# Building a chunk's edge one-hot with four VectorE instructions of two tiles in place of one of eight

### Which function is being tuned?

```python
# layer 0, edge attention            # layer 1, dot attention, twice, 4 heads
e  = leaky_relu([h_src, h_dst, ef] @ W_attn)      # e = (ft[src] * ft[dst]).sum(-1) / 4
ex = exp(e - segment_max(e, dst)[dst])
z  = segment_sum(ex / segment_sum(ex, dst)[dst] * m, dst)

# layer 2, spline, twice
Z   = einsum('ni,kio->nko', x, W)
msg = (1 - frac) * Z[src, 0] + frac * Z[src, 1]
out = segment_sum(msg, dst) / max(count, 1) + x @ lw + b

# layer 3
h_prime = segment_sum(h[src] * edge_weight[src], dst)      # with self loops
```

### What does the change do?

The one VectorE comparison that fills a `hot` buffer for eight tiles becomes four comparisons of two tiles (128x256) each, in a row on the same engine. The last of them signals `hot_rdy`.

```diff
             def one_hot_edges(k0, j):
 
                 v.wait_ge(b_free, t_b.next())
-                V.tensor_tensor(hot[:, j % 2, :].rearrange("p (s n) -> p s n", n=P),
-                                iotaF[:, :].unsqueeze(1).to_broadcast([P, CH, P]),
-                                relC[:, ds(k0, CH)].unsqueeze(2).to_broadcast([P, CH, P]),
-                                ALU.is_equal).then_inc(hot_rdy, 1)
+                for r in range(0, CH, 2):
+                    ins = V.tensor_tensor(hot[:, j % 2, r * P:(r + 2) * P].rearrange("p (s n) -> p s n", n=P),
+                                          iotaF[:, :].unsqueeze(1).to_broadcast([P, 2, P]),
+                                          relC[:, ds(k0 + r, 2)].unsqueeze(2).to_broadcast([P, 2, P]),
+                                          ALU.is_equal)
+                ins.then_inc(hot_rdy, 1)
```

### Where does the old version spend its time?

The page is one execution under the profiler, slowest core; times in us unless marked ns, Lnnn a source line. Parts: engine busy times, 40 slices in busy tenths (PEclk is TensorE's granted clock), DMA queues, the critical chain, the costliest instruction groups (busy, mean ns, idle before and its releaser), DMA issues.

```text
span 15013.8 us, 155978 instructions
## 1 busy us (share of the span) xinstructions
PE 8143.6 (54%) x36062; PEld 7485.6 (50%) x36063; DVE 5527.0 (37%) x10201; ACT 988.4 (7%) x2824; POOL 11103.7 (74%) x9743
## 2 busy tenths in 40 slices
PE   3988886666666566666433333433333444444442
PEld 3777776566656556666433333333333444444442
DVE  2333333444445344444422222322222333333333
ACT  1111111000000000000000000000000000000000
POOL 4777773777776677777477777577777588888885
PEclk5555555555555555555555555555555555555555
DMA  4333331122221222222111111111111344444444
GB/s 135 70 70 74 77 77 37 43 50 50 49 48 35 50 47 46 46 46 48 41 50 50 50 50 50 47 50 50 50 50 50 57 68 70 68 69 69 68 70 109
DMA packets 950561, 874.97 MB, mean 58 GB/s; under 512 B 565876, under 2 KB 686786, under 8 KB 946364
## 3 DMA queue, kind: packets, MB, share of 16 engines
q0 software_dynamic: 492512, 427.63, 17.8%
q1 hardware_dynamic: 457947, 446.42, 10.3%
HBM read 778.23 MB, written 95.05 MB: 58 GB/s over the span
## 4 chain that ended last, share of the span: by engine, by line
POOL 68%; issue 21%; PE 4%; DMA 3%; DVE 2%; SPq 0%; POOLq 0%; ACT 0%; DVEq 0%; ACTq 0%
POOL ring L524 39%; POOL sums L542 14%; POOL linN L524 11%; POOL hN L524 3%; DMA sums<-ring,idxb 2%; PE acc L742 2%; PE acc L716 1%; PE acc L709 0%; DMA big<-sums 0%; PE acc L778 0%; PE acc L783 0%; DMA relrow<-rel_d 0%; POOL big L511 0%; DVE hN L1362 0%; PE acc L732 0%
## 5 line engine op out<-in xcount | busy, mean ns | idle before, releaser
L524 POOL DMA_INDIRECT ring<-tab,idxb x5728 | 6195.4, 1082 | 2434.0 <-issue 1744.1
L742 PE MATMUL acc<-msg,hot 128*128 128x65 f32 (+1 forms) x16160 | 3429.9, 408 | 2879.6 <-DVE msg L1261 2840.1
L742 PEld LDWEIGHTS acc<-msg,hot 128*128 128x128 f32 x16160 | 3337.5, 319 | 2995.6 <-issue 2995.4
L542 POOL DMA_INDIRECT sums<-ring,idxb x1616 | 2588.9, 1602 | 603.8 <-issue 439.6
L524 POOL DMA_INDIRECT linN<-tab,idxb x1776 | 1728.0, 973 | 541.3 <-issue 541.3
L783 PE MATMUL acc<-dstN,hot 128*128 x6464 | 1452.0, 423 | 857.0 <-DVE hot L1094 856.1
L783 PEld LDWEIGHTS acc<-dstN,hot 128*128 128x128 f32 x6464 | 1400.8, 331 | 924.3 <-issue 923.6
L849 PE MATMUL acc<-dstN,hot 128*128 x3232 | 741.5, 424 | 1639.9 <-DVE hot L1094 1639.9
L849 PEld LDWEIGHTS acc<-dstN,hot 128*128 128x128 f32 x3232 | 704.7, 331 | 1676.7 <-issue 1676.7
L1100 DVE TENSOR_TENSOR hot<-iotaF,relC 128x1024 f32<-128x1024 f32 x1010 | 1234.1, 1222 | 675.9 <-PE acc L742 651.6
L1254 DVE TENSOR_TENSOR msg<-ring,invC 128x512 f32<-128x512 f32 x404 | 279.7, 692 | 3039.3 <-DMA ring<-tab,idxb 3039.3
(11 more groups left out here) (234 smaller groups left out, 5046.4 us busy)
## 6 DMA issues: line engine op xcount, KB each, us to landing
relrow<-rel_d SPq DMA_DIRECT2D x808, 256.0 KB
ring<-keyR_d SPq DMA_DIRECT2D x202, 512.0 KB, 4.7
ring<-tab,idxb POOLq DMA_INDIRECT x5728, 2.5
efs<-eft_dram SPq DMA_DIRECT2D x202, 256.0 KB
linN<-tab,idxb POOLq DMA_INDIRECT x1776
sums<-ring,idxb POOLq DMA_INDIRECT x1616, 3.2
sums<-linN SPq DMA_DIRECT2D x16, 1568.0 KB, 17.5
big<-sums SPq DMA_DIRECT2D x16, 1568.0 KB, 7.0
```

The costliest lines, as they stand in the source:

```text
L524: pool.indirect_dma_start(slot(kind, j)[:, r, :], None, table, bass.IndirectOffsetOnAxis(ap=idxb[:, j, r:r + 1], axis=0)).then_inc(g_row[j ...
L542: pool.indirect_dma_start(sums_d[j * CH + r], bass.IndirectOffsetOnAxis(ap=idxb[:, j, r:r + 1], axis=0), sums_out[:, j, r * D:(r + 1) * D] ...
L742: ins = T.matmul(accF[:, ds(at[r], cols)], hot[:, j % 2, r * P:(r + 1) * P], rhs(r), start=False, stop=False)
```

### What were the times without the change?

| | before |
|---|---|
| median of three runs | 15038.59 us |
| span of the profiled execution | 15013.8 us |
| busy: GpSimd, TensorE, VectorE | 74%, 54%, 37% |
| chain that ended last, by engine | GpSimd 68%, issue 21%, TensorE 4%, DMA 3%, VectorE 2% |
| gathers into `ring` (L524) | 5728, mean 1082 ns, 6195.4 us in all |
| gathers into `linN` (L524) | 1776, mean 973 ns |
| first and last one-hot of L1100 | at 372.2 us and 11686.1 us |

### What was expected?

The prediction took GpSimd's issue of gathers to bound the kernel where the change acts. From 15039 us it took 202 us for spline and 273 us for attention, about 14565 us, and predicted 14570 us, range 14380 to 15200 us.

### Did it help?

Faster: a run takes 2.8% less time than it did.

| | before | after |
|---|---|---|
| median of four runs each | 15044.16 us | 14617.35 us |
| ratio, 95% interval | | 0.9715 (0.9701 to 0.9729) |
| span of the profiled execution | 15013.8 us | 14610.1 us |
| first pass: start to the first matmul of L783 | 2579.8 us | 2545.5 us |
| two dot passes: from there to the first product of the spline passes | 4739.1 us | 4535.2 us |

The kernel is 2.85% faster. The stages give back 34, 204 and 167 us, 405 us together, against 404 us between the two spans. What comes behind them (3316 us before, 3318 us after) does not use the changed function and gives nothing.

What follows compares the result with a forecast made beforehand.

Steps and rivals of the forecast that it cites:

- Four comparisons cost VectorE 0.27 us more a chunk, and nobody waits for it: At the one-hot: four instructions of 256 take about 1.49 us, 0.27 us more; TensorE does not wait, as VectorE idles beforehand.
- Gathers get in between two comparisons in a row: At the split one-hot: a met gather waits only for the rest of one quarter, 0.1 to 0.3 us.
- Spline: 404 x 0.5 = 202 us less: In 404 spline chunks: GpSimd's wait of 0.61 us at the one-hot shrinks, saving 0.5 us each, 202 us.
- Attention: 606 x 0.45 = 273 us less: In 606 attention chunks: the 0.90 us wait shrinks, but freed gathers meet other comparisons and multiplies; about 273 us less.
- TensorE and VectorE have slack against it: Where the change acts: GpSimd's issue of gathers bounds the kernel, the last-ending chain being 68% GpSimd; the other engines have slack.
- The rival: At the one-hot: back-to-back comparisons let nobody in, met gathers wait 0.27 us longer, about 15250 us; slower by over 0.2%: 0.27.

### Why was the prediction right, and which step of it missed?

The prediction was 14570 us, the measured time 14617 us, inside the range of 14380 to 15200 us. The main cause of the gain is the one it named. GpSimd's issue of gathers bounds most of the kernel, and while VectorE compares two SBUF operands, a gather's issue stands still. One comparison of eight tiles held it for 0.90 us on average in dot attention and 0.61 us in the spline passes; with four of two tiles, 866 of the 888 gathers that asked before the last comparison were in by the next boundary between two of them. By the traces, gathers lost 743 us at this comparison before and 149 us after. With the comparison left in one piece and one of its inputs read from PSUM, the kernel took 14411 us, 0.9614 of its before, and gathers beside it took 0.94 us, what a gather takes beside an idle VectorE. With it in one piece and both inputs in SBUF, moved 0.2 us later by a small copy ahead of it, the kernel was 0.55% slower.

Point by point:

- **Four comparisons cost VectorE 0.27 us more a chunk, and nobody waits for it.** Nearly so: busy time at the line rose from 1234 to 1451 us, 0.21 us a chunk, and the group takes 1.43 us in place of 1.22. TensorE still set the pace of chunks in dot attention.
- **Gathers get in between two comparisons in a row.** It held. The prediction had taken it from one gather beside scans in a row, and saw an opposite one, a gather of 2.64 us that sat out the comparison and all four multiplies behind it; both kinds exist, and nothing ahead of the result told which of them comparisons would follow. It read the gather beside the scans as ending 0.81 us after the first scan's end. The first scan ran from 3627.54 to 3627.96 us and the gather ended at 3628.71 us, so it was 0.75 us, which still is the first boundary. Among the four short multiplies of the messages gathers often got in at no boundary before the end; in other kernels they did.
- **Spline: 404 x 0.5 = 202 us less.** Measured 167 us. The wait at the comparison fell from 610 to 143 ns, 0.47 us, but gathers now meet the products ahead of it for 29 us in place of 17, and the median gather of that run was 3 ns longer (3222 x 0.003 = 10 us).
- **Attention: 606 x 0.45 = 273 us less.** Measured 238 us, very unevenly: 204 us in the 404 chunks of dot attention, 0.50 us a chunk, and 34 us in the 202 chunks of the first pass, 0.17 us a chunk. The forecast of 0.45 us was too low for the one and far too high for the other, and that their mean, 0.39 us, came near it is in part luck. This is the step that failed, "TensorE and VectorE have slack against it": in the first pass gathers waited 102 us less (162 to 59 us), but TensorE, busy 1767 of 2000 us there, bounded the pass once GpSimd gave way, and two thirds of what GpSimd saved did not shorten it. With one input of the comparison in PSUM the gathers' extra time there fell further, to 28 us, and the pass still took 2549 us, against 2546 with the change. The sentence was read from shares over the whole span, and the first pass has its own.
- **The rival, that a row of comparisons shuts gathers out as one.** It did not hold for comparisons. Yet its mechanism shows elsewhere: with eight comparisons of one tile the kernel gained only 1.5%, since gathers that passed the comparisons at once arrived as the four multiplies began. In the dot passes 339 gathers met the multiplies and lost 0.94 us each on average, and none of the 322 that asked before the last multiply got in between.

The Trainium skill, page "SBUF — State Buffer", section "Who interferes with whom", says that a VectorE instruction with two SBUF inputs contends with a GpSimd instruction that reads SBUF, and one with at most one such input, outside the 2-port modes, does not. For the comparison the traces agree, 1.84 us for a gather beside the first and 0.94 us beside the second. The page calls the lock held for the whole instruction. For the comparisons the traces agree, with 588 gathers let in at the second boundary of the four; the multiplies, at which gathers waited for the end of all four in the kernel with eight comparisons, show that a boundary is no promise. Not shown here is why the `tensor_scalar` that makes the nodes' one-hot, with one tensor from SBUF, held gathers up too (38 us before the change).

What stays open is why boundaries between the 128x128 multiplies are passed over in some kernels, and those between comparisons hardly ever. The eight comparisons are as short (284 ns) and as close as the multiplies, so length does not tell it. Nor do the multiplies alone: with one input of the comparison in PSUM all 197 gathers that asked before the last of them were in by the next boundary, against none of 322 with eight comparisons. What differs is the moment at which the gather asks and what it met before; no run here set the two apart.

### What carries over to other kernels?

Where GpSimd issues gathers back to back and bounds the kernel, look for gathers that end at a fixed distance after a VectorE instruction: they were shut out by it. Taking one of that instruction's two inputs from PSUM removes the wait altogether (3.9% here) and costs VectorE nothing; splitting it buys most of that (2.9% with four pieces, 3.1% with two, which the intervals do not tell apart), and finer pieces can lose half of it again (1.5% with eight), because a gather let through here meets another instruction there. Price such a gain by stage, with the engine that bounds each one next.

### What did the runs show of the hardware?

- A gather's issue (an indirect DMA of 128 rows) takes 0.94 us. If it is shut out, it ends 0.81 to 0.82 us after the end of a comparison or a product with both inputs in SBUF, and 0.75 to 0.76 us after that of a scan.
- Reading one tensor from SBUF is not always harmless: before the change 270 gathers met the `tensor_scalar` that makes the nodes' one-hot from a bf16 row (0.49 or 0.75 us long) and lost 38 us. Over 100 gathers that asked while VectorE ran nothing else ended 0.12 us after it, so they were held at a later point of their issue.
- VectorE is hardly slowed in turn: the one comparison took 1211 to 1252 ns in all 1010 cases before, 965 of them with a gather shut out, and the group of four mostly took 1.48 to 1.50 us where a gather was let in at its very start, 1.43 us otherwise (medians of 150 and 860 groups).
- A `tensor_tensor` of 128x1024 f32 takes the same with one input from PSUM (1221 ns) as with both from SBUF (1222 ns).
- Instructions in a row overlap at their ends: four comparisons of 420 ns took 1.43 us, eight of 284 ns took 1.70 us.
- The issue of gathers and TensorE's chunks can lock in step: of 378 chunks of dot attention that follow another at once, most of them 3.4 us long, 253 held exactly two gathers and one wait of over 0.8 us with one comparison of eight tiles, and 296 with eight of one.
